# An eight-core RWKV layer: half of the weight loads go from GpSimd's DMA queue to ScalarE's, and a normalisation step from ScalarE to VectorE

## The chip, the cores and the metric

One Trainium2 chip, all eight cores, one program on each. The cores share no data: each takes 4096 of the 32768 tokens (two sequences of 16384, four cores on each) and holds a full copy of the weights. The metric is the time on the device of the slowest core, in microseconds (us). Two runs of the kernel before took 9396.57 and 9399.85 us (median 9398.21).

## The reference, cut to what matters

Every layer normalisation is over the 2048 channels of a token. `x` is 2 x 16384 x 2048.

```
x = x + layernorm(attn(layernorm(x)))
x = x + layernorm(ffn(layernorm(x)))

attn:  last = x shifted by one token
       k = (x*mk + last*(1-mk)) @ Wk.T      v, r in the same way with mv, mr
       wkv = decaying sums over the tokens of exp(k)*v and of exp(k), one over the other
       out = (wkv * sigmoid(r)) @ Wo.T
ffn:   y1 = x @ up + b_up + x @ la @ lb     up: 2048 x 8192, 4-bit numbers times a scale per 64
       y2 = relu(y1) @ down + ...           down: 8192 x 2048, in the same way
```

## The kernel before, in words

A core works in 8 blocks of 512 tokens (the loop on line 730). Ahead of them lies a preparation of some 1600 us: the weights are read, the 4-bit ones dequantised, transposed on TensorE and written to DRAM in bf16 (`wkt`, `wvt`, `wrt`, `wot`, `wut`, `wdt`), and a warm-up computes the state that the scan starts from.

A block has these stages, and in each the weights are streamed again from DRAM in pieces of 512 KB:

- **First norm** (`ln1`, line 714), for four tiles of 128 tokens: ScalarE sums the tile and its squares (lines 269, 272), VectorE and ScalarE turn the sums into mean and 1/std (VectorE's last step, line 294, writes -mean/std, `snb`), ScalarE writes the normalised tile `xn_tok` (line 717), and TensorE transposes it (line 306). `xn_tok` is one buffer: the next tile's sums use it as scratch, so the tiles go one after the other.
- **k, v and r** (`proj_chanmajor`, line 747, called by `kvr_proj`): 16 output tiles each, 16 matmuls of 128x512 per tile into one of 8 PSUM banks. Even tiles are copied out of PSUM by VectorE (line 778), odd ones by ScalarE (line 781). After every tile of v, `scan_part1` runs the scan of that tile, mostly on VectorE, with three ScalarE steps: exp (line 793), ln (line 830), exp (line 833). After every fourth tile of r, ScalarE takes the sigmoid of four tiles (line 844).
- **Output projection** (`proj_tokmajor`, line 586, with `wot`): four column groups `ec` of 64 matmuls, each with four weight pieces of 16 matmuls. ScalarE copies each group's four banks out (line 897).
- **Second norm** (lines 902 to 925): the same steps, with the apply on ScalarE at line 917.
- **Up** (lines 938 to 975): 64 output tiles, each 16 matmuls (line 959) and a small one (line 962), and then ScalarE's relu out of PSUM (line 972).
- **Down** (`proj_tokmajor` with `wdt`): first 64 small matmuls (line 985), then four groups of 260 matmuls with 16 weight pieces each, copied out by VectorE (line 1010). Then the last norm, and the store.

The order of the work is the order in which the program calls `p.emit`: each engine has one list, its instructions run in the order of their calls, and `emit` puts the needed semaphore waits in front of each. A DMA is an entry in the list of the engine that issues it. Weight pieces go to a ring of eight buffers `wh0` to `wh7` (`whalf`, line 573); a load waits until the piece that lay in its buffer eight loads ago has been used. Before the change the even pieces are issued by SyncE (SP), which does nothing but issue DMAs, and the odd ones by GpSimd (POOL), which has little else to do. Two lines say how that reads in the code of the up stage, and the emit of the relu stands behind the matmuls, later in the same turn of the loop:

```
                p.emit("y" if oc % 2 == 0 else "g",
                       lambda e, a=buf, o2=oc: e.dma_start(
```

Of the kernel before, what the change touches and what calls it, by code (L numbers as in the profile page):

```python
# [7 lines left out]
F32 = mybir.dt.float32  # L8
# [26 lines left out]
class Prog:  # L35
# [3 lines left out]
    def __init__(self):  # L39
        self.q = {e: [] for e in self.ENGS}  # L40
        semnames = (["st", "sv", "ss", "sg"] + ["sy%d" % i for i in range(8)]
                    + ["sgd%d" % i for i in range(6)])
        self.semnames = semnames
        self.cnt = {s: 0 for s in semnames}
        self.floor = {e: {} for e in self.ENGS}
        self.lw = {}
        self.lr = {}
        self.rr = {"y": 0, "g": 0}

    def emit(self, eng, fn, r=(), w=(), dma=False):  # L50
        if dma:
            if eng == "y":
                self.rr["y"] += 1
                sem = "sy%d" % (self.rr["y"] % 8)
            elif eng == "g":
                self.rr["g"] += 1
                sem = "sgd%d" % (self.rr["g"] % 6)
            else:
                raise ValueError(eng)
            inc = 16  # L60
        elif eng == "g":
            sem, inc = "sg", 1
        else:
            sem, inc = ENG_SEM[eng], 1
        waits = {}

        def need(s, c):
            if c > waits.get(s, 0):
                waits[s] = c

        if dma and self.cnt[sem] > 0:
            need(sem, self.cnt[sem])
        for k in r:
            x = self.lw.get(k)
            if x:
                need(*x)
        for k in w:
            x = self.lw.get(k)
            if x:
                need(*x)  # L80
            for s2, c2 in self.lr.get(k, {}).items():
                need(s2, c2)
        fl = self.floor[eng]
        waits = {s2: c2 for s2, c2 in waits.items() if c2 > fl.get(s2, 0)}
        for s2, c2 in waits.items():
            fl[s2] = c2
        self.cnt[sem] += inc
        cafter = self.cnt[sem]
        self.q[eng].append((waits, fn, sem, inc))
        for k in w:  # L90
            self.lw[k] = (sem, cafter)
            self.lr[k] = {}
        for k in r:
            self.lr.setdefault(k, {})[sem] = cafter
        return sem, cafter
# [5 lines left out]
def build_program(nblocks=NBLK, debug=False):  # L101
# [86 lines left out]
    SVAR, _ = sb("svar0", [TT, 8], F32)  # L188
    SSTD, _ = sb("sstd0", [TT, 8], F32)
    SRSTD, _ = sb("srstd0", [TT, 8], F32)  # L190
    SNB, _ = sb("snb", [TT, 8], F32)
    PSC = [sb("pscale%d" % i, [TT, 32], F32)[0] for i in range(2)]
    ONEB, _ = sb("onebf", [1, 512], BF16)
    PIN_I = [X[:, 0:D].bitcast(I32), X[:, D:2 * D].bitcast(I32)]
# [46 lines left out]
    def ln_stats3(src_ap, src_keys, junk_ap, junk_keys, c=0):  # L241
        ks = "%d" % c
        p.emit("s", lambda e, a=src_ap, j=junk_ap, cc=c: e.activation(
            out=j, in_=a, func=AF.Square, accum_out=SSQ[:, cc:cc + 1]),
            r=src_keys, w=list(junk_keys) + ["ssq" + ks])
        p.emit("v", lambda e, cc=c: e.tensor_scalar(
            out=SVAR[:, cc:cc + 1], in0=SSQ[:, cc:cc + 1], scalar1=1.0 / D, scalar2=EPS,
            op0=ALU.mult, op1=ALU.add), r=["ssq" + ks], w=["svar" + ks])
        p.emit("v", lambda e, cc=c: e.scalar_tensor_tensor(
            SMSQ[:, cc:cc + 1], SMEAN[:, cc:cc + 1], 1.0, SMEAN[:, cc:cc + 1],  # L250
            ALU.mult, ALU.mult), r=["smean" + ks], w=["smsq" + ks])
        p.emit("v", lambda e, cc=c: e.tensor_sub(
            SVAR[:, cc:cc + 1], SVAR[:, cc:cc + 1], SMSQ[:, cc:cc + 1]),
            r=["smsq" + ks], w=["svar" + ks])
        p.emit("s", lambda e, cc=c: e.activation(
            out=SSTD[:, cc:cc + 1], in_=SVAR[:, cc:cc + 1], func=AF.Ln),
            r=["svar" + ks], w=["sstd" + ks])
        p.emit("s", lambda e, cc=c: e.activation(
            out=SRSTD[:, cc:cc + 1], in_=SSTD[:, cc:cc + 1],
            func=AF.Exp, scale=NEGH[:, 0:1]),  # L260
            r=["sstd" + ks, "negh"], w=["srstd" + ks])
        p.emit("v", lambda e, cc=c: e.scalar_tensor_tensor(
            SNB[:, cc:cc + 1], SMEAN[:, cc:cc + 1], -1.0, SRSTD[:, cc:cc + 1],
            ALU.mult, ALU.mult),
            r=["smean" + ks, "srstd" + ks], w=["snb" + ks])

    def ln_stats(src_ap, src_keys, junk_ap, junk_keys, c=0):
        ks = "%d" % c
        p.emit("s", lambda e, a=src_ap, j=junk_ap, cc=c: e.activation(  # L269
            out=j, in_=a, func=AF.Identity, accum_out=SSUM[:, cc:cc + 1]),  # L270
            r=src_keys, w=list(junk_keys) + ["ssum" + ks])
        p.emit("s", lambda e, a=src_ap, j=junk_ap, cc=c: e.activation(
            out=j, in_=a, func=AF.Square, accum_out=SSQ[:, cc:cc + 1]),
            r=src_keys, w=list(junk_keys) + ["ssq" + ks])
        p.emit("v", lambda e, cc=c: e.tensor_scalar_mul(
            SMEAN[:, cc:cc + 1], SSUM[:, cc:cc + 1], 1.0 / D),
            r=["ssum" + ks], w=["smean" + ks])
        p.emit("v", lambda e, cc=c: e.scalar_tensor_tensor(
            SMSQ[:, cc:cc + 1], SSUM[:, cc:cc + 1], 1.0 / (D * D), SSUM[:, cc:cc + 1],
            ALU.mult, ALU.mult), r=["ssum" + ks], w=["smsq" + ks])  # L280
        p.emit("v", lambda e, cc=c: e.tensor_scalar(
            out=SVAR[:, cc:cc + 1], in0=SSQ[:, cc:cc + 1], scalar1=1.0 / D, scalar2=EPS,
            op0=ALU.mult, op1=ALU.add), r=["ssq" + ks], w=["svar" + ks])
        p.emit("v", lambda e, cc=c: e.tensor_sub(
            SVAR[:, cc:cc + 1], SVAR[:, cc:cc + 1], SMSQ[:, cc:cc + 1]),
            r=["smsq" + ks], w=["svar" + ks])
        p.emit("s", lambda e, cc=c: e.activation(
            out=SSTD[:, cc:cc + 1], in_=SVAR[:, cc:cc + 1], func=AF.Ln),
            r=["svar" + ks], w=["sstd" + ks])
        p.emit("s", lambda e, cc=c: e.activation(  # L290
            out=SRSTD[:, cc:cc + 1], in_=SSTD[:, cc:cc + 1],
            func=AF.Exp, scale=NEGH[:, 0:1]),
            r=["sstd" + ks, "negh"], w=["srstd" + ks])
        p.emit("v", lambda e, cc=c: e.scalar_tensor_tensor(
            SNB[:, cc:cc + 1], SMEAN[:, cc:cc + 1], -1.0, SRSTD[:, cc:cc + 1],
            ALU.mult, ALU.mult),
            r=["smean" + ks, "srstd" + ks], w=["snb" + ks])

    tg_alt = [0]

# [281 lines left out]
    def proj_tokmajor(lhs_fn, lhs_keys_fn, wsrc3d_fn, n_s, banks,  # L582
# [6 lines left out]
        def emit_load(hh):  # L589
            buf, bkey = whalf()  # L590
            bufs[hh * 4] = (buf, bkey)
            p.emit("y" if hh % 2 == 0 else "g",
                   lambda e, a=buf, s_=hh * 4: e.dma_start(  # L593
                out=a.rearrange("p (s c) -> p s c", s=4), in_=wsrc3d_fn(s_)),
                r=list(wkey_src), w=[bkey], dma=True)
# [118 lines left out]
    def ln1(t):  # L714
        xap = X[:, t * D:(t + 1) * D]
        ln_stats(xap, xkeys(t), XT, ["xn_tok"], c=t)
        p.emit("s", lambda e, a=xap, cc=t: e.activation(  # L717
            out=XT, in_=a, func=AF.Identity, scale=SRSTD[:, cc:cc + 1],
            bias=SNB[:, cc:cc + 1]),
            r=xkeys(t) + ["snb%d" % t, "srstd%d" % t], w=["xn_tok"])  # L720
        for g in range(4):
            dst = XN.rearrange("p (s c) -> p s c", s=ND, c=513)[:, g * 4:g * 4 + 4,
                                                               1 + t * TT:1 + (t + 1) * TT]
            transpose_group(XT[:, g * 512:(g + 1) * 512], ["xn_tok"], 4,
                            dst, ["XN%d" % (g * 4 + j) for j in range(4)])
# [4 lines left out]
    for b in range(nblocks):  # L730
# [16 lines left out]
        def proj_chanmajor(wsrcb, n_oc, rhs_fn, rhs_keys_sub, dst_fn, wkey_src,  # L747
                           evac=None, post_oc=None):
            for oc in range(n_oc):
                buf, bkey2 = whalf()  # L750
                p.emit("y" if oc % 2 == 0 else "g",
                       lambda e, a=buf, o2=oc: e.dma_start(
                    out=a[:, 0:ND * TT].rearrange("p (s c) -> p s c", s=ND),
                    in_=wsrcb[o2].rearrange("(s q) cc -> q s cc", q=TT)),
# [159 lines left out]
        for t in range(TBT):  # L914
            xap = X[:, t * D:(t + 1) * D]
            ln_stats3(xap, xkeys(t), XT, ["xn_tok"], c=t)
            p.emit("s", lambda e, a=xap, cc=t: e.activation(
                out=XT, in_=a, func=AF.Identity, scale=SRSTD[:, cc:cc + 1],
                bias=SNB[:, cc:cc + 1]),
                r=xkeys(t) + ["snb%d" % t, "srstd%d" % t], w=["xn_tok"])  # L920
            for g in range(4):
                dst = XN.rearrange("p (s c) -> p s c", s=ND, c=513)[:, g * 4:g * 4 + 4,
                                                                   1 + t * TT:1 + (t + 1) * TT]
# [14 lines left out]
        for hc4 in range(NHC):  # L938
# [5 lines left out]
            for j4 in range(4):  # L944
                oc = hc4 * 4 + j4
                buf, bkey2 = whalf()
                p.emit("y" if oc % 2 == 0 else "g",
                       lambda e, a=buf, o2=oc: e.dma_start(  # L948
                    out=a[:, 0:ND * TT].rearrange("p (s c) -> p s c", s=ND),
                    in_=wut[o2].rearrange("(s q) hh -> q s hh", q=TT)),  # L950
# [199 lines left out]
```

How the kernel before makes its waits and increments, by code:

```python
        @block.sync  # L1042
        def _(sync):
            eng_holder["y"] = sync
            for waits, fn, sem, inc in p.q["y"]:
                for s2, c2 in waits.items():
                    sync.wait_ge(sems[s2], c2)
                if fn is not None:
                    inst = fn(sync)
                    if inc:
                        inst.then_inc(sems[sem], inc)
# [1 line left out]
        @block.tensor  # L1053
        def _(tensor):
            for waits, fn, sem, inc in p.q["t"]:
                for s2, c2 in waits.items():
                    tensor.wait_ge(sems[s2], c2)
                if fn is not None:
                    inst = fn(tensor)
                    if inc:
                        inst.then_inc(sems[sem], inc)
# [1 line left out]
        @block.vector  # L1063
        def _(vector):
            for waits, fn, sem, inc in p.q["v"]:
                for s2, c2 in waits.items():
                    vector.wait_ge(sems[s2], c2)
                if fn is not None:
                    inst = fn(vector)
                    if inc:
                        inst.then_inc(sems[sem], inc)
# [1 line left out]
        @block.scalar  # L1073
        def _(scalar):
            for waits, fn, sem, inc in p.q["s"]:
                for s2, c2 in waits.items():
                    scalar.wait_ge(sems[s2], c2)
                if fn is not None:
                    inst = fn(scalar)
                    if inc:
                        inst.then_inc(sems[sem], inc)
```

## Time and profile before

| | us |
|---|---|
| median of two runs | 9398.21 |
| the profiled execution | 9390.89 |
| its span on the slowest core (core 1) | 9389.4 |
| spans of the eight cores | 9365.7 to 9389.4 |
| TensorE busy with matmuls | 6704.2 (71%) |
| VectorE busy | 2521.7 (27%) |
| ScalarE busy | 2023.4 (22%) |
| GpSimd busy | 1015.0 (11%) |

The profile is that of core 1. The granted TensorE clock is given as a share of 2.4 GHz: 1.00 is 2.4 GHz and 0.50 is 1.2 GHz, and over the whole span it was 0.847 on this core. The stretches named below are of one block (from about 3050 to 4048 us); the eight blocks are alike. A "wait" is idle time of an engine, put down to what came last before its next instruction. DMA-issuing instructions of SP are not counted as busy, those of GpSimd are.

### The profile page before, as it was taken

What the parts mean: (1) busy time and instruction counts of PE and PEld (TensorE: products, weight loads), DVE (VectorE), ACT (ScalarE), POOL (GpSimd) and SP (SyncE); (2) the same over time, 40 slices, a digit from 0 to 9 for tenths busy, and PEclk for the clock granted to TensorE, in tenths of its full rate; (3) what the DMA queues carried; (4) which work ended last, traced back from release to release, by engine and by line L of the source; (5) the groups of instructions that cost most, each with busy time, mean ns of one, the idle gap of its engine ahead of it and who ended that gap; (6) DMA issues with size and microseconds to landing.
All of it is one profiled execution on the core that took longest, in us unless ns stands there. A gap on an engine that the chain in (4) does not pass through costs nothing.

```text
span 9389.4 us, 85313 instructions; the slowest of 8 cores (9365.7 to 9389.4 us)
## 1 busy us (share of the span) xinstructions
PE 6704.2 (71%) x30502; PEld 3290.6 (35%) x30502; DVE 2521.7 (27%) x4093; ACT 2023.4 (22%) x2556; POOL 1015.0 (11%) x1037
## 2 busy tenths in 40 slices
PE   1444443569955996599658966796679667975798
PEld 1444443234422443244323432343234323432343
DVE  1333334620053005400440035102610261016201
ACT  2333332231023102220222022302221213111310
POOL 1111110001010101010101100110011000100010
PEclk9666666789977997799888988898889888987899
DMA  3777777336352644254434443454345434543354
GB/s 90 228 225 230 230 226 190 72 83 133 126 126 72 133 138 121 76 112 141 127 88 95 139 126 92 94 137 125 92 97 136 128 88 99 133 148 72 98 131 132
DMA packets 1368907, 1204.08 MB, mean 128 GB/s; under 512 B 1045753, under 2 KB 1212363, under 8 KB 1335601
## 3 DMA queue, kind: packets, MB, share of 16 engines
q1 hardware_dynamic: 1224338, 661.34, 27.3%
q0 software_dynamic: 144160, 537.29, 21.1%
q8 instruction: 257, 4.21, 0.2%
q14 instruction: 152, 1.25, 0.1%
HBM read 1063.91 MB, written 134.57 MB: 128 GB/s over the span
## 4 chain that ended last, share of the span: by engine, by line
PE 64%; DVE 17%; ACT 9%; issue 6%; DMA 2%; DVEq 0%; SPq 0%; ACTq 0%; POOL 0%; POOLq 0%
PE pbw L611 24%; PE pbw L959 20%; PE pbw L763 10%; PE pbw L497 5%; DVE Oar L482 3%; PE pbw L306 2%; ACT Xar L478 2%; PE pbw L962 2%; DVE scant L798 2%; DVE scant L802 2%; PE pbw L985 1%; DVE MXar L739 1%; DVE diff L736 1%; DVE scant L820 1%; ACT scant L833 1%
## 5 line engine op out<-in xcount | busy, mean ns | idle before, releaser
L959 PE MATMUL pbw<-XNar,wh 128*128 128x512 bf16 x8192 | 1875.9, 381 | 0.0
L763 PE MATMUL pbw<-MXar,wh 128*128 128x512 bf16 x4096 | 970.0, 402 | 702.5 <-DVE MXar L739 652.3
L611 PE MATMUL pbw<-wh,VRar 128*128 128x512 bf16 x6144 | 1333.0, 380 | 0.0
L959 PEld LDWEIGHTS pbw<-XNar,wh 128*128 128x128 bf16 x8192 | 760.1, 98 | 981.6 <-issue 117.5
L497 PE MATMUL pbw<-identf,Oar 128*128 128x128 f32 x2048 | 456.3, 416 | 754.2 <-DVE Oar L482 754.2
L611 PEld LDWEIGHTS pbw<-wh,VRar 128*128 128x128 bf16 x6144 | 597.8, 98 | 731.7 <-issue 13.6
L763 PEld LDWEIGHTS pbw<-MXar,wh 128*128 128x128 bf16 x4096 | 411.3, 101 | 1260.5 <-issue 824.5
L306 PE MATMUL pbw<-identf,xn_tok 128*128 128x128 f32 x1040 | 234.2, 419 | 855.3 <-ACT xn_tok L717 443.1
L497 PEld LDWEIGHTS pbw<-identf,Oar 128*128 128x128 f32 x2048 | 415.5, 225 | 790.2 <-issue 790.2
L989 DVE CAST l2e<-pbw 16x512 bf16<-16x512 f32 x8 | 5.4, 678 | 2118.7 <-PE pbw L985 2118.7
L763 PE MATMUL pbw<-VRar,wh 128*128 128x512 bf16 x2048 | 481.8, 399 | 123.8 <-ACT VRar L781 72.4
L1010 DVE COPY Oar<-pbw 128x512 f32<-128x512 f32 x128 | 79.5, 684 | 1737.3 <-PE pbw L1000 1737.3
L269 ACT ACTIVATE xn_tok<-Oar 128x2048 f32<-128x2048 f32 x64 | 121.8, 1904 | 1923.3 <-DVE Oar L1010 1923.3
L948 POOL DMA_DIRECT2D wh<-wut x256 | 294.4, 1150 | 2236.4 <-PE pbw L962 2051.4
L306 PEld LDWEIGHTS pbw<-identf,xn_tok 128*128 128x128 f32 x1040 | 211.8, 225 | 879.2 <-issue 879.2
L611 PE MATMUL pbw<-wh,MXar 128*128 128x512 bf16 x2048 | 447.3, 380 | 0.0
L611 PE MATMUL pbw<-wh,scant 128*128 128x512 bf16 x2048 | 447.3, 380 | 0.0
L482 DVE SCALAR_TENSOR_TENSOR Oar<-Xar 128x2048 f32<-128x2048 int32 x128 | 293.4, 2292 | 407.3 <-ACT Xar L478 407.3
L507 ACT CAST Oar<-pbw 128x1024 bf16<-128x1024 f32 x192 | 194.3, 1012 | 926.8 <-PE pbw L497 740.3
L593 POOL DMA_DIRECT2D wh<-wdt x256 | 191.8, 749 | 1749.6 <-PE pbw L611 1524.7
L972 ACT ACTIVATE VRar<-pbw,bupc 128x512 bf16<-128x512 f32 x256 | 175.9, 687 | 870.4 <-PE pbw L962 870.4
L763 PEld LDWEIGHTS pbw<-VRar,wh 128*128 128x128 bf16 x2048 | 206.0, 102 | 398.2 <-issue 182.9
(153 smaller groups left out, 5630.0 us busy)
## 6 DMA issues: line engine op xcount, KB each, us to landing
wh<-wut SPq DMA_DIRECT2D x256, 512.0 KB
wh<-wut POOLq DMA_DIRECT2D x256, 512.0 KB, 5.5
wh<-wdt SPq DMA_DIRECT2D x256, 512.0 KB
wh<-wdt POOLq DMA_DIRECT2D x256, 512.0 KB, 4.0
Xar<-wupq SPq DMA_DIRECT2D x64, 1024.0 KB
Xar<-wdnq SPq DMA_DIRECT2D x64, 1024.0 KB
wh<-wkt SPq DMA_DIRECT2D x80, 512.0 KB
wh<-wvt SPq DMA_DIRECT2D x80, 512.0 KB
```

What stands on the lines that cost most here:

```text
L306: last = e.transpose(bk[:, j * TT:(j + 1) * TT], a[:, j * TT:(j + 1) * TT], IDF)
L478: p.emit("s", lambda e, b=psc, d=sx: e.copy(out=d.rearrange("p (a b) -> p a b", a=32), in_=b.unsqueeze(2).broadcast_to([TT, 32, 64])), r=[ ...
L482: p.emit("v", lambda e, b=inb, s2=sx, d=dq: e.scalar_tensor_tensor(d, b, -7.5, s2, ALU.add, ALU.mult), r=ink + sxk, w=dqk)
L497: last = e.transpose(bk[:, j * TT:(j + 1) * TT], d[:, s * TT:(s + 1) * TT], IDF)
L507: p.emit("s", lambda e, gg=g, bk=wb, t=tb: e.copy(out=t.rearrange("p (s c) -> p s c", s=ND)[:, gg * 8:gg * 8 + 8, :], in_=bk[:, 0:8 * TT]. ...
L593: lambda e, a=buf, s_=hh * 4: e.dma_start(out=a.rearrange("p (s c) -> p s c", s=4), in_=wsrc3d_fn(s_)),
L611: li = e.matmul(PB[banks[t]][:], lhs_fn(ss, t), a, start=ff, stop=ll)
L763: li = e.matmul(PB[bk][:], a[:, s * TT:(s + 1) * TT], rhs_fn(s), start=(s == 0), stop=(s == ND - 1))
L798: p.emit("v", lambda e, ss=s: e.tensor_tensor_scan(SC["sc_sa"], LAM[:, ss:ss + 1].broadcast_to([TT, 512]), SC["sc_pv"], CA[:, ss:ss + 1], ...
L802: p.emit("v", lambda e, ss=s: e.tensor_tensor_scan(SC["sc_sb"], LAM[:, ss:ss + 1].broadcast_to([TT, 512]), SC["sc_p"], CB[:, ss:ss + 1], A ...
L948: lambda e, a=buf, o2=oc: e.dma_start(out=a[:, 0:ND * TT].rearrange("p (s c) -> p s c", s=ND), in_=wut[o2].rearrange("(s q) hh -> q s hh", ...
L959: li = e.matmul(PB[bk][:], a[:, s * TT:(s + 1) * TT], xnt(s), start=(s == 0), stop=False)
```

## The change

The odd weight pieces are issued by ScalarE's queue in place of GpSimd's, at all three places that load weights in the blocks (lines 592, 751 and 947), and ScalarE gets six DMA semaphores of its own. The apply of the norms on lines 717 and 917 goes from ScalarE (x/std + (-mean/std)) to VectorE ((x - mean)/std), and the VectorE step that wrote -mean/std goes. Everything else stays, the even pieces on SP among it. In the changed kernel line numbers are up to 5 lower.

```diff
@@ emit
+            elif eng == "s":
+                self.rr["s"] += 1
+                sem = "ssd%d" % (self.rr["s"] % 6)
@@ ln_stats and ln_stats3
-        p.emit("v", lambda e, cc=c: e.scalar_tensor_tensor(
-            SNB[:, cc:cc + 1], SMEAN[:, cc:cc + 1], -1.0, SRSTD[:, cc:cc + 1],
-            ALU.mult, ALU.mult),
-            r=["smean" + ks, "srstd" + ks], w=["snb" + ks])
@@ emit_load in proj_tokmajor
-            p.emit("y" if hh % 2 == 0 else "g",
+            p.emit("y" if hh % 2 == 0 else "s",
@@ ln1, and the same in the second norm
-        p.emit("s", lambda e, a=xap, cc=t: e.activation(
-            out=XT, in_=a, func=AF.Identity, scale=SRSTD[:, cc:cc + 1],
-            bias=SNB[:, cc:cc + 1]),
-            r=xkeys(t) + ["snb%d" % t, "srstd%d" % t], w=["xn_tok"])
+        p.emit("v", lambda e, a=xap, cc=t: e.tensor_scalar(
+            out=XT, in0=a, scalar1=SMEAN[:, cc:cc + 1], scalar2=SRSTD[:, cc:cc + 1],
+            op0=ALU.subtract, op1=ALU.mult),
+            r=xkeys(t) + ["smean%d" % t, "srstd%d" % t], w=["xn_tok"])
@@ proj_chanmajor, and the same in the up stage
-                p.emit("y" if oc % 2 == 0 else "g",
+                p.emit("y" if oc % 2 == 0 else "s",
```

The instruction lists of ScalarE show what this moves. First the start of the up stage in the kernel before, on ScalarE: the last transposed tiles of the norm are copied to `XNar`, then come the relus from the PSUM banks (`pbw0` is two banks), and nothing else.

```order
L316 CAST XNar<-pbw1 128x4x128
L316 CAST XNar<-pbw2 128x4x128
L972 ACTIVATE VRar<-pbw0,bupc 128x512 x2
L972 ACTIVATE VRar<-pbw1,bupc 128x512 x2
L972 ACTIVATE VRar<-pbw2,bupc 128x512 x2
```

The same place on ScalarE in the changed kernel; `wh1<-wut` is the load of an odd weight piece.

```order
L311 CAST XNar<-pbw1 128x4x128
L311 CAST XNar<-pbw2 128x4x128
L967 ACTIVATE VRar<-pbw0,bupc 128x512
L943 DMA wh1<-wut 128x16x128
L967 ACTIVATE VRar<-pbw0,bupc 128x512
L967 ACTIVATE VRar<-pbw1,bupc 128x512
L943 DMA wh3<-wut 128x16x128
```

The load of piece 1 now stands behind the relu of tile 0, and that of piece 3 behind the relu of tile 2; on GpSimd all 32 odd loads of the stage stood in a row with nothing between them.

The second place is the v stage on ScalarE, in the kernel before: the three scan steps of a tile (exp from `Oar`, ln, exp with `neg1`), and before those of an odd tile its copy out of PSUM.

```order
L793 ACTIVATE scant<-Oar 128x512
L830 ACTIVATE scant<-scant 128x512
L833 ACTIVATE scant<-scant,neg1 128x512
L781 CAST VRar<-pbw1 128x512
L793 ACTIVATE scant<-Oar 128x512
```

The same rows in the changed kernel.

```order
L788 ACTIVATE scant<-Oar 128x512
L825 ACTIVATE scant<-scant 128x512
L828 ACTIVATE scant<-scant,neg1 128x512
L747 DMA wh3<-wvt 128x16x128
L776 CAST VRar<-pbw1 128x512
L788 ACTIVATE scant<-Oar 128x512
```

The load of an odd piece of v now stands behind the last scan step of the even tile ahead of it, and the copy and the scan of the odd tile stand behind the load.

## Rows read from the trace of the kernel before

**Rows 1.** The page: busy time of TensorE, and the chain by engine.

```profile
PE 6704.2 (71%) x30502; PEld 3290.6 (35%) x30502; DVE 2521.7 (27%) x4093; ACT 2023.4 (22%) x2556; POOL 1015.0 (11%) x1037
PE 64%; DVE 17%; ACT 9%; issue 6%; DMA 2%; DVEq 0%; SPq 0%; ACTq 0%; POOL 0%; POOLq 0%
```

**Rows 2.** Windows of up, k, v, output projection: length, busy, clock, DMA share, GB/s.

```profile
3053.00:3303.00 250.00, 250.00 (x1088) 100.67 (x1086) 0.56 (x1) 43.28 (x63) 34.45 (x31) 1.00 0.63 134
...
3636.00:3693.00 57.00, 56.98 (x258) 25.54 (x259) 23.63 (x40) 5.21 (x9) 9.20 (x8) 0.98 0.63 140
3693.00:3840.00 147.00, 65.53 (x255) 26.43 (x253) 115.66 (x205) 31.92 (x53) 9.19 (x8) 0.72 0.27 61
...
3895.00:3951.00 56.00, 55.13 (x256) 24.75 (x254) 2.58 (x5) 9.40 (x16) 7.53 (x9) 1.00 0.56 151
```

**Rows 3.** Waits: engine, what for, from whom: total us, times, longest.

```profile
POOL wh L752 <- PE pbw L763: 2128.8, 160, 107.5
...
POOL wh L948 <- PE pbw L962: 2051.4, 224, 76.4
```

**Rows 4.** Line 948, the up stage's weight loads: durations in ns, landing in us.

```profile
L948 SPq DMA_DIRECT2D wh<-wut x256: 359/360/1864, 1990.0 to 9086.0; - x128
L948 POOL DMA_DIRECT2D wh<-wut x256: 1148/1148/1167, 1993.9 to 9085.7; - x128
...
DMA to landing us min/median/max: 5.1/5.5/8.8
```

**Rows 5.** Timeline of the up stage: start, us, instruction; brackets: idle before.

```profile
3099.35 0.38 PE L962 MATMUL pbw<-l1e,bupx 16*128 16x512 bf16 x1
...
3099.83 0.69 ACT L972 ACTIVATE VRar<-pbw,bupc 128x512 bf16<-128x512 f32 x1 [3.23 <-PE pbw L962]
```

**Rows 6.** Timeline near the start: a 32 KB load of SP and its user.

```profile
33.09 0.33 SPq L384 DMA_DIRECT2D tok<-uplb  x1
34.90 0.62 ACT L386 CAST tok<-tok 16x512 bf16<-16x512 f32 x1 [1.89 <-DMA tok<-uplb]
```

**Rows 7.** Timeline of the v stage: an even tile's scan ends, the odd one's begins.

```profile
3760.32 0.72 ACT L833 ACTIVATE scant<-scant,neg 128x512 f32<-128x512 f32 x1
3760.95 0.56 ACT L781 CAST VRar<-pbw 128x512 bf16<-128x512 f32 x1
...
3761.41 0.63 ACT L793 ACTIVATE scant<-Oar 128x512 f32<-128x512 f32 x1
...
3761.65 5.25 PE L763 MATMUL pbw<-VRar,wh 128*128 128x512 bf16 x16 [2.70 <-ACT VRar L781]
...
3762.94 0.69 DVE L796 TENSOR_TENSOR scant<-scant,VRar 128x512 f32<-128x512 f32 x1
...
3769.70 0.72 ACT L833 ACTIVATE scant<-scant,neg 128x512 f32<-128x512 f32 x1
```

**Rows 8.** Timeline of the v stage, TensorE alone: two tiles of 16 matmuls.

```profile
3733.26 3.61 PE L763 MATMUL pbw<-VRar,wh 128*128 128x512 bf16 x16 [1.67 <-DVE VRar L778]
3742.30 6.38 PE L763 MATMUL pbw<-VRar,wh 128*128 128x512 bf16 x16 [5.44 <-ACT VRar L781]
```

**Rows 9.** Timeline of ScalarE: copy and sigmoid in r, copies of the output projection.

```profile
3881.15 0.59 ACT L781 CAST VRar<-pbw 128x512 bf16<-128x512 f32 x1 [6.32 <-PE pbw L763]
3881.83 1.91 ACT L844 ACTIVATE VRar<-VRar 128x2048 bf16<-128x2048 bf16 x1
...
3908.78 2.05 ACT L897 COPY Oar<-pbw 128x512 f32<-128x512 f32 x4 [11.23 <-PE pbw L611]
```

**Rows 10.** Timeline of the first norm: 1/std, -mean/std, apply, transposes.

```profile
3605.70 0.29 ACT L290 ACTIVATE srstd<-sstd,negh 128x1 f32<-128x1 f32 x1
3606.10 0.16 DVE L294 SCALAR_TENSOR_TENSOR snb<-smean,srstd 128x1 f32<-128x1 f32 x1 [0.79 <-ACT srstd L290]
3606.41 2.09 ACT L717 ACTIVATE xn_tok<-Xar,snb,srstd 128x2048 f32<-128x2048 f32 x1 [0.41 <-DVE snb L294]
```

**Rows 11.** Line 906: VectorE's apply of another norm, durations min/median/max in ns.

```profile
L906 DVE TENSOR_SCALAR Oar<-Oar,smean,srstd x32: 1340/1342/1344, 2022.9 to 8820.8; 128x2048 f32<-128x2048 f32 x32
```

More of the change, by code:

```diff
@@ L41, in __init__ @@
         semnames = (["st", "sv", "ss", "sg"] + ["sy%d" % i for i in range(8)]
-                    + ["sgd%d" % i for i in range(6)])
+                    + ["sgd%d" % i for i in range(6)]
+                    + ["ssd%d" % i for i in range(6)])
         self.semnames = semnames
@@ L47, in __init__ @@
         self.lr = {}
-        self.rr = {"y": 0, "g": 0}
+        self.rr = {"y": 0, "g": 0, "s": 0}
     def emit(self, eng, fn, r=(), w=(), dma=False):
@@ L190, in build_program @@
     SRSTD, _ = sb("srstd0", [TT, 8], F32)
-    SNB, _ = sb("snb", [TT, 8], F32)
     PSC = [sb("pscale%d" % i, [TT, 32], F32)[0] for i in range(2)]
@@ L293, in ln_stats @@
             r=["sstd" + ks, "negh"], w=["srstd" + ks])
[L294 to L297, printed above, removed]
     tg_alt = [0]
@@ L916, in build_program @@
             ln_stats3(xap, xkeys(t), XT, ["xn_tok"], c=t)
[L917 to L920, printed above, removed]
+            p.emit("v", lambda e, a=xap, cc=t: e.tensor_scalar(
+                out=XT, in0=a, scalar1=SMEAN[:, cc:cc + 1], scalar2=SRSTD[:, cc:cc + 1],
+                op0=ALU.subtract, op1=ALU.mult),
+                r=xkeys(t) + ["smean%d" % t, "srstd%d" % t], w=["xn_tok"])
             for g in range(4):
@@ L946, in build_program @@
                 buf, bkey2 = whalf()
-                p.emit("y" if oc % 2 == 0 else "g",
+                p.emit("y" if oc % 2 == 0 else "s",
                        lambda e, a=buf, o2=oc: e.dma_start(
```

## The prediction

> **What bounds the kernel now.** I read the page's totals first [rows 1]. TensorE is busy 71% of the span and holds 64% of the chain of work that ended last; VectorE holds 17%, ScalarE 9%, DMA 2%, GpSimd nothing. So in most of the program the matmuls follow each other and everything else is hidden, the weight loads above all. The windows show it by stage [rows 2]: in the up stage TensorE is busy for all of 250 us at full clock (1.00), in k and in the output projection nearly so, while the DMA engines are busy 0.56 to 0.63 of the time. Only v is different: TensorE is busy 65.5 of 147 us at a mean clock of 0.72, and VectorE 115.7 us. There the scan sets the pace.
>
> The waits say why no load is ever late [rows 3]: GpSimd's loads wait for TensorE, over 2000 us in total in the up stage and as much in k, v and r. Those are waits for a free buffer of the ring: a load goes out the moment its buffer is free, eight pieces ahead of its use. That next to nothing else stands in this queue makes it possible.
>
> **The moved loads.** Per block 96 of them move: 32 of up, 32 of down, 24 of k, v and r, 8 of the output projection. What counts is no longer when their buffer is free but when ScalarE gets to them, and in four stages that is late.
>
> *How long a load takes.* Not shown: a 512 KB load from ScalarE. SP's small load of 32 KB reached its user 1.8 us after it began [rows 6], and a piece of up keeps all 16 DMA engines for 250 us x 0.63 / 64 = 2.5 us [rows 2]: together 4.3 us, an estimate for a piece alone. GpSimd's loads of the same pieces landed after 5.1, 5.5 and 8.8 us (least, median, most), of which the first 1.15 us are its own work [rows 4]; SP's issue takes 0.36 us and ScalarE's I put at the same, within the 4.3. In the up stage SP's load of a later even piece is released by the same matmul as ScalarE's odd one, so two pieces of 2.5 us share the engines: 4.3 us if ours goes first, 6.8 if both end together. I take 5.5 us there, which is also GpSimd's median, and 4.3 us elsewhere. The ends are 4.3 and 8.8 us.
>
> *Up.* The small matmul of an even tile ends at 3099.73, its relu starts 0.1 us later and takes 0.69 [rows 5]. The load of the next odd piece stands behind that relu, so it starts 0.8 us after the tile's end, lands 5.5 us later, and TensorE starts 0.1 us after that: 6.4 us idle before each odd tile, where there was none. The even tile behind it finds its piece, as SP's queue runs on ahead. Then the clock. In v, 16 matmuls took 3.61 us after 1.67 us of idling but 6.38 after 5.44 us, and 5.25 after 2.70 [rows 8, 7]. At 1.2 GHz a 512-column matmul takes 0.427 us and at 2.4 about 0.22, so after such a gap the engine ran at half clock for some 3.6 to 5.9 us, and lost half of that. I charge 2.4 us per gap (ends 1.8 and 2.95): 8.8 us per pair of tiles, 32 pairs, 282 us a block.
>
> *v.* The load of an odd piece stands behind the last scan step of the even tile, which ends at 3761.04; VectorE began the odd tile's scan at 3762.94, 1.9 us later [rows 7]. Now: load 4.3, TensorE's start 0.1, 16 matmuls at half clock 6.4, and, 0.1 us on, the copy and the exp of the odd tile 1.1 (from 3760.95 to 3762.04) and 0.1 to VectorE: 12.1 us. The eight odd tiles get 10.2 us later each: 82 us. Before, TensorE was ahead of the scan by the eight PSUM banks, so this cover is lost whole.
>
> *k.* ScalarE's only other work is the copy of the odd tiles, 0.6 us. The load of an odd piece is released by the copy of the odd tile before, 0.7 us after that tile, and the even tile between covers 3.5 us (57 us for 258 matmuls [rows 2], times 16). So 0.7 + 4.3 + 0.1 - 3.5 = 1.6 us per pair, seven times (the first load goes out early): 11 us. The clock held after 1.67 us of idling [rows 8], so I charge none.
>
> *r.* As in k four times, 6.4 us. Three times the sigmoid, 1.9 us [rows 9], stands ahead of the load as well: 3.6 us each, 10.8. The first odd load of r stands behind the whole scan of the last v tile: its scan starts at 12.1 in the clock of the v step above and its last step ends 7.5 us later (3762.94 to 3770.42 [rows 7]), at 19.6, so TensorE goes on at 24.0; it had ended the first r tile at 14.3. That is 9.7 us, and 2.4 for the clock. Sum 29 us.
>
> *Output projection.* A group's two odd loads stand behind the four copies of the group before, 2.05 us [rows 9]. A piece here keeps the DMA engines 1.9 us (0.56 of the 3.5 us that 512 KB take at 151 GB/s [rows 2]), so it lands after 3.7 us. 2.15 + 3.8 - 3.45 of cover by the first piece's matmuls = 2.5 us for three groups, and 2.7 (copy and sigmoid) + 3.8 - 3.45 = 3.0 for the first: 10.5 us.
>
> *Down.* Nothing stands between ScalarE's loads there, since VectorE copies out; the first two wait for the last relu, under the 64 small matmuls. I cost it at nothing; without that cover it would be one gap of 6.4 us a block. GpSimd's spared work costs and gives nothing, as no step of the chain is on it.
>
> The Trainium skill speaks otherwise (DMA: Bandwidth & Descriptors, "Issuing engines are not separate DMA queues"): issuing on several engines only saves the sequencer's issue time, "usually small relative to the DMA itself". By that rule the move would be free and only the norm below would count, the first rival. The trace bears the rule out for the transfer and has no row against it; it says nothing of what stands ahead of a load in a queue.
>
> **The norm.** 1/std is there at 3605.99, the -mean/std step and the apply end at 3608.50 [rows 10], and TensorE waits for them. VectorE can start when the removed step did, 3606.10, and its like on line 906 takes 1.34 us [rows 11]: 3607.44, so 1.06 us earlier. ScalarE's own 2.09 us go, and the next tile's sums still wait for the transposes, so nothing more is won. Eight tiles a block: -8.5 us. The ends are 0 (VectorE late) and twice as much.
>
> **The sum.** 282 + 82 + 11 + 29 + 10.5 - 8.5 = 406 us a block, eight blocks: 3248 us on the profiled execution's 9391, which lies 0.08% under the median: 12,640 us.
>
> **The rivals.**
> - *The loads are not held* (not slower). If ScalarE's queue let the loads out as their buffers came free, as GpSimd's did, only the norm would count: 9391 - 8 x 8.5 = 9323 us. It decides where a load goes out at least two tiles (7.8 us) before its use. Against it: the copy on line 781 at 3760.95 [rows 7], for which TensorE idled 2.70 us, came only after the scan step ahead of it had run. ScalarE takes its list in order.
> - *The load goes out beside the instruction ahead of it.* A DMA needs ScalarE's queue and not its arithmetic, so it may start when the relu, copy, sigmoid or scan step ahead starts. With 4.3 us per load and the smaller clock loss: up 32 x (0.1 + 4.3 + 0.1 + 1.8) = 202, v 8 x 8.35 = 67 (0.7 us earlier, matmuls 5.25), k 7 x 1.0, r 10.8 + 4 x 1.0 + 3 x 1.6 = 20 (first gap 9.0 + 1.8), output projection 1.1 + 3 x 0.45 = 2.5, norm -8.5: 290 a block, 11,710 us. For it: steps of ScalarE overlap by 0.1 us [rows 7]. No row shows a DMA on ScalarE. The Trainium skill (TensorE: Matmul & The Clock Gate, "Architectural detail: the array is 16× 32×32, not 1× 128×128") gives ScalarE a strict-FIFO queue 8 deep ahead of the engine, which speaks for this rival; no run here shows it.
> - *The loads are slower.* At 8.8 us in the up stage, where two hardware queues now meet, and 5.5 elsewhere: up 32 x (0.8 + 8.8 + 0.1 + 2.95) = 405, and with 1.2 us (1.8 in the output projection) more per late load v 8 x 11.4 = 91, k 7 x 2.8 = 20, r 39, output projection 18, norm -8.5: 564 a block, 13,900 us. For it: GpSimd's worst landing. Against it: its median and least are close together, 5.5 and 5.1 [rows 4], and the DMA engines have 0.37 of the stage free.
>
> **How the numbers follow.** The forecast 0.60, loads beside the instruction ahead 0.20, slower loads 0.15, loads not held 0.04, other 0.01. The range from 11,500 to 13,900 us takes in the middle three and leaves out the ends of the last. A measurement of this kernel can tell about 2% from no change; the first rival's -0.7% counts as the same. Faster 0.01, same 0.04, slower 0.95.
>
> **What would show it.** Right: in the up stage TensorE waits for the DMA of `wh` before every odd tile, some 6 us, 256 times, at a mean clock well under 1.00; ScalarE's loads come 0 to 0.8 us behind the relu's start; v grows from 147 to some 230 us; the down stage keeps its length. Wrong: no idle time of TensorE for `wh`, or a down stage that is longer too, or gaps in which the load had long landed.

## The result, and the profile after

The changed kernel is slower: it takes 12,138 to 12,213 us, and its time stands to that of the kernel before as 1.295 to 1 (95% interval 1.291 to 1.2985). The profiled execution took 12,161.64 us, with a span of 12,160.1 on the slowest core, 2771 us more than before. Many runs on these chips, of the kernel before too, had one die (cores 0 to 3 or 4 to 7) or both at a lower clock; all comparisons leave those out, and where too few whole runs were left for an interval, the dies that kept the clock stand in their place, each with the median span of its four cores.

The forecast was slower, 12,640 us within 11,500 to 13,900. Direction and place were right. The loss is some 15% smaller than forecast: 2771 us, where 3249 were forecast.

The page first: busy time, the DMA queues, and the chain that ended last. They answer to [rows 1].

```profile
PE 7416.0 (61%) x30502; PEld 3454.8 (28%) x30502; DVE 2597.8 (21%) x4028; ACT 1899.2 (16%) x2492; POOL 262.4 (2%) x269
...
q1 hardware_dynamic: 1224338, 661.34, 20.7%
q10 hardware_dynamic: 1093632, 402.70, 13.8%
q0 software_dynamic: 33568, 134.58, 3.7%
...
PE 53%; DMA 21%; DVE 12%; ACT 8%; issue 5%; DVEq 0%; SPq 0%; ACTq 0%; POOLq 0%; POOL 0%
```

DMA held 2% of the chain and now holds 21%: 0.21 x 12,160 is some 2550 us in which the chain waited for a load to land. A queue that was not there before, q10, carries the 403 MB of the moved loads. TensorE runs the same 30,502 matmuls but is busy 712 us longer with them; the filled gap below shows this to be the clock's part.

The waits of TensorE for the weight loads, none of which existed in the blocks before, where GpSimd's loads waited for TensorE [rows 3]. Columns: engine and line, what for and from whom, total us, times, longest.

```profile
PE pbw L954 <- DMA wh<-wut: 1370.0, 256, 8.9
PE pbw L758 <- DMA wh<-wvt: 1173.0, 64, 19.5
...
PE pbw L758 <- DMA wh<-wrt: 162.5, 64, 9.9
```

256 is every odd tile of up (32 in each of eight blocks), 64 every odd tile of v and of r. The v waits are long, but most of each is the scan's own time; the window tells what they cost. The windows of one block (length, busy times, then granted clock, DMA share, GB/s), in the order up, down, k, v, r, output projection:

```profile
3519.00:4014.00 495.00, 320.77 (x1089) 118.08 (x1088) 0.68 (x1) 43.35 (x63) 0.00 (x0) 0.80 0.35 69
4029.00:4254.00 225.00, 225.00 (x1041) 100.96 (x1040) 8.12 (x13) 0.00 (x0) 0.00 (x0) 1.00 0.42 131
4343.00:4407.00 64.00, 55.70 (x245) 23.82 (x245) 23.61 (x40) 4.10 (x7) 0.00 (x0) 0.97 0.55 124
4407.00:4627.00 220.00, 73.12 (x257) 28.35 (x256) 116.64 (x205) 32.87 (x53) 0.00 (x0) 0.67 0.17 38
4627.00:4704.00 77.00, 58.17 (x257) 24.79 (x256) 19.00 (x31) 13.59 (x15) 0.00 (x0) 0.93 0.46 109
4704.00:4765.00 61.00, 56.35 (x259) 24.85 (x257) 2.58 (x5) 8.66 (x14) 0.00 (x0) 1.00 0.48 138
```

Two windows of the kernel before that belong beside these, down and r:

```profile
3318.00:3544.00 226.00, 225.59 (x1042) 100.90 (x1040) 8.44 (x14) 0.00 (x0) 20.96 (x28) 1.00 0.41 131
...
3840.00:3894.00 54.00, 53.33 (x241) 23.89 (x242) 19.34 (x32) 12.35 (x13) 6.86 (x7) 0.97 0.55 140
```

Against the windows before [rows 2], up grew by 245 us, v by 73, k by 7 and the output projection by 5, and r by 23. Down, whose loads moved as well, kept its length: from its first large matmul to its last matmul are 225.4 us in both traces, at full clock. The growth is 353 us a block; less some 8 for the norm, 345, and eight times that is 2760 of the 2771 us.

Two pairs of tiles in the up stage, on TensorE and ScalarE, show how a gap comes about (start, us, instruction; brackets: idle before and what ended it):

```profile
3522.60 0.38 PE L957 MATMUL pbw<-l1e,bupx 16*128 16x512 bf16 x1
3523.08 0.69 ACT L967 ACTIVATE VRar<-pbw,bupc 128x512 bf16<-128x512 f32 x1 [8.62 <-PE pbw L957]
3523.15 0.37 ACTq L943 DMA_DIRECT2D wh<-wut  x1
...
3527.48 5.32 PE L954 MATMUL pbw<-XNar,wh 128*128 128x512 bf16 x16 [4.50 <-DMA wh<-wut]
...
3532.74 0.38 PE L957 MATMUL pbw<-l1e,bupx 16*128 16x512 bf16 x1
...
3537.13 0.69 ACT L967 ACTIVATE VRar<-pbw,bupc 128x512 bf16<-128x512 f32 x1 [3.23 <-PE pbw L957]
3537.20 0.37 ACTq L943 DMA_DIRECT2D wh<-wut  x1
...
3541.45 5.22 PE L954 MATMUL pbw<-XNar,wh 128*128 128x512 bf16 x16 [4.42 <-DMA wh<-wut]
```

The even tile ends at 3522.98, ScalarE's relu starts 0.10 us later, and its DMA 0.07 us after the relu's start, not after its end. TensorE then waits 4.50 us for the piece, and its 16 matmuls take 5.32 us where they took 3.66. In the rest of the stage every second gap is about a microsecond longer than these two, and over the 256 gaps the mean wait is 5.35 us. Line 954's busy time is 2444.2 us, and its line 959 of the page before had 1875.9: 568 us, 2.2 us per gap.

How long the loads of up take from issue to landing, on line 943 (durations in ns, landing in us; least, median, most), to be read with [rows 4]:

```profile
L943 SPq DMA_DIRECT2D wh<-wut x256: 359/360/2803, 2113.3 to 11821.4; - x128
L943 ACTq DMA_DIRECT2D wh<-wut x256: 366/366/398, 2212.3 to 11875.1; - x128
...
DMA to landing us min/median/max: 4.0/5.2/8.5
```

And the v stage, at the end of an even tile's scan, as [rows 7]:

```profile
4447.79 0.72 ACT L828 ACTIVATE scant<-scant,neg 128x512 f32<-128x512 f32 x1
4447.86 0.37 ACTq L747 DMA_DIRECT2D wh<-wvt  x1
...
4452.25 8.06 PE L758 MATMUL pbw<-VRar,wh 128*128 128x512 bf16 x28 [19.04 <-DMA wh<-wvt]
...
4457.82 0.59 ACT L776 CAST VRar<-pbw 128x512 bf16<-128x512 f32 x1 [9.30 <-PE pbw L758]
4458.30 0.63 ACT L788 ACTIVATE scant<-Oar 128x512 f32<-128x512 f32 x1
4459.04 0.69 DVE L791 TENSOR_TENSOR scant<-scant,VRar 128x512 f32<-128x512 f32 x1 [8.54 <-ACT scant L788]
```

The chain of the forecast, link by link: last scan step, load, matmuls, copy, exp, and only then VectorE, which had idled 8.54 us. From the end of the scan step (4448.51) to VectorE's start are 10.5 us, 8.6 more than before.

The norm, as [rows 10]:

```profile
4281.27 0.29 ACT L289 ACTIVATE srstd<-sstd,negh 128x1 f32<-128x1 f32 x1
4281.67 1.34 DVE L712 TENSOR_SCALAR xn_tok<-Xar,smean,srstd 128x2048 f32<-128x2048 f32 x1 [0.79 <-ACT srstd L289]
```

From 1/std (4281.56) to the end of the apply are 1.45 us; before they were 2.51. The gain is 1.06 us per tile, as forecast.

### The profile page after: what moved, and what is told of

It is laid out like the page before. It is cut to its first block, busy times and chain, and to the rows that moved or that the text cites. A ratio compares the mean times of both kernels' runs of the same rounds, so it can differ in the third digit from the quotient of the medians.

```text
span 12160.1 us, 84520 instructions; the slowest of 8 cores (12101.5 to 12160.1 us)
## 1 busy us (share of the span) xinstructions
PE 7416.0 (61%) x30502; PEld 3454.8 (28%) x30502; DVE 2597.8 (21%) x4028; ACT 1899.2 (16%) x2492; POOL 262.4 (2%) x269
## 4 chain that ended last, share of the span: by engine, by line
PE 53%; DMA 21%; DVE 12%; ACT 8%; issue 5%; DVEq 0%; SPq 0%; ACTq 0%; POOLq 0%; POOL 0%
PE pbw L954 20%; PE pbw L606 17%; DMA wh<-wut 10%; PE pbw L758 7%; PE pbw L492 3%; DMA wh<-wrt 2%; DMA wh<-wvt 2%; DMA wh<-wkt 2%; DVE Oar L477 2%; PE pbw L301 2%; ACT Xar L473 2%; ACT xn_tok L271 2%; ACT xn_tok L268 2%; PE pbw L957 1%; DVE scant L793 1%
## 5 line engine op out<-in xcount | busy, mean ns | idle before, releaser
L954 PE MATMUL pbw<-XNar,wh 128*128 128x512 bf16 x8192 | 2444.2, 464 | 1370.0 <-DMA wh<-wut 1370.0
L954 PEld LDWEIGHTS pbw<-XNar,wh 128*128 128x128 bf16 x8192 | 901.3, 115 | 2796.0 <-issue 2273.2
L758 PE MATMUL pbw<-VRar,wh 128*128 128x512 bf16 x2048 | 574.9, 450 | 1173.0 <-DMA wh<-wvt 1173.0
L497 DVE CAST Oar<-pbw 128x1024 bf16<-128x1024 f32 x192 | 235.1, 1225 | 432.6 <-PE pbw L492 338.6
L606 PEld LDWEIGHTS pbw<-wh,MXar 128*128 128x128 bf16 x2048 | 200.4, 98 | 241.7
```

Of the source, the lines that this page charges most:

```text
L497: p.emit("v", lambda e, gg=g, bk=wb, t=tb: e.tensor_copy(t.rearrange("p (s c) -> p s c", s=ND)[:, gg * 8:gg * 8 + 8, :], bk[:, 0:8 * TT].r ...
L606: li = e.matmul(PB[banks[t]][:], lhs_fn(ss, t), a, start=ff, stop=ll)
L758: li = e.matmul(PB[bk][:], a[:, s * TT:(s + 1) * TT], rhs_fn(s), start=(s == 0), stop=(s == ND - 1))
L954: li = e.matmul(PB[bk][:], a[:, s * TT:(s + 1) * TT], xnt(s), start=(s == 0), stop=False)
```

## The experiments

The theory: the whole slowdown comes from the place of the loads in ScalarE's list. The rivals: the VectorE apply costs something; a load from ScalarE's queue is slower wherever it stands, or two hardware queues hinder each other; the matmuls after a gap are slow for another reason than the clock.

### Loads back on GpSimd, the norm alone

```diff
-            p.emit("y" if hh % 2 == 0 else "s",
+            p.emit("y" if hh % 2 == 0 else "g",
```

and the same at the two other places.

> The changed kernel with the odd loads given back to GpSimd's queue; the norm's apply stays on VectorE. Theory A (all of the slowdown is the place of the loads in ScalarE's list): the loads are hidden again and only the norm's gain is left, 64 tiles x 1.0 us in the changed kernel's trace, so 9390 - 64 = about 9326 us, ratio 0.993. Theory B (the VectorE apply costs something too, since VectorE is the pacing engine of v): 9390 us or above, ratio 1.00 or more.

Measured: two times of 9345 and 9354 us, with 9380 for the shortest of before beside them; there are too few for an interval. I ran the same kernel again:

> The same kernel as the first experiment (odd loads on GpSimd, the norm's apply on VectorE), again, as that one's comparison came out unclear: its two shortest times were 9345 and 9354 us against 9380 for the shortest of before. Theory A: 9326 us by the trace's 1.0 us per tile; by those two times some 40 us less than before, ratio 0.993 to 0.997. Theory B (the gain is not there): 1.00.

Measured: the profiled execution took 9354.59 us, its cores 9304 to 9353; the shortest of before beside it was 9388. Again no interval. Against the span of 9389.4 us before, the slowest core gained 36 us. Dies give more (for these kernels those with a mean granted clock of 0.845 or above): the 15 of both series lie from 9312 to 9334 us (middle 9325), and the 28 of the kernel before that ran beside the experiments from 9363 to 9398 us (middle 9374). That is 48 us less, without overlap, so theory B is not what is seen. It is also less than the 64 us of theory A, and no run shows why. All the slowdown is gone, so all of it came with the loads.

### Loads on ScalarE, the norm back

The other half: the kernel before with nothing changed but the loads.

```diff
-            p.emit("y" if hh % 2 == 0 else "g",
+            p.emit("y" if hh % 2 == 0 else "s",
```

> The kernel before with the odd loads on ScalarE and nothing else: the norm's apply is back on ScalarE. If the two parts of the change add up, 12150 + 64 x 1.0 = about 12215 us, ratio 1.30. If the apply on ScalarE also held the next loads, or VectorE's apply delays the scan, it lies more than 30 us from that.

Measured: two times, 12,192 and 12,274 us, ratio 1.3034 (1.285 to 1.322). They lie 23 us under and 59 us over the 12,215, and the interval is too wide to decide on 30 us. Dies (0.79 or above) decide it better: three lie at 12,168 to 12,174 us (middle 12,171), and 13 of the changed kernel at 12,112 to 12,149 us (middle 12,125). So the norm is worth 46 us with the loads late, as it was worth 48 us with the loads hidden. The two parts add up.

### Only the up stage on ScalarE

```diff
 # proj_tokmajor, proj_chanmajor
-                p.emit("y" if oc % 2 == 0 else "s",
+                p.emit("y" if oc % 2 == 0 else "g",
```

> The changed kernel with only the up stage's odd loads on ScalarE, all other odd loads back on GpSimd. By the lengths of the stages in the changed kernel's trace, up grew from 250 to 495 us a block: 9326 + 8 x 245 = about 11290 us, ratio 1.202, and v, k, r and output projection at their lengths of before. If the stages act on each other (the late loads of one filling the ring of the next), it lies more than 100 us away from that.

Measured: 11,268 to 11,297 us, ratio 1.201 (1.197 to 1.205), within 25 us of the sum. Of all the waits for `wh` in the blocks only one row is left:

```profile
PE pbw L954 <- DMA wh<-wut: 1382.5, 256, 7.6
```

By dies (eight, 11,255 to 11,278 us, middle 11,268) up alone makes 1942 of the 2800 us by which the changed kernel's 12,125 lies above the 9325 of the loads back on GpSimd. The 857 us that are left are eight times 107, and the windows of v, k, r and output projection had grown by 108 us together. So the stages hardly act on each other: what a stage loses comes from its own late loads.

### The same loads, four tiles earlier in the program

The loads stay on SP and ScalarE. Only the place of the call moves, so that ScalarE comes to them four tiles before their use:

```diff
-            for oc in range(n_oc):
-                buf, bkey2 = whalf()
-                p.emit("y" if oc % 2 == 0 else "s", ...
+            got = [load(oc) for oc in range(4)]
+            for oc in range(n_oc):
+                if oc + 4 < n_oc:
+                    got.append(load(oc + 4))
+                buf, bkey2 = got[oc]
```

and the same in the up stage; `load` is the old emit.

> The changed kernel with the loads of k, v, r and up written four tiles earlier in the program, still on SP and ScalarE; the output projection is as it was. Theory A (the place in ScalarE's list): the gaps go, except the first odd load of r, which still stands behind the last scan step of v (some 7 us a block), and the output projection's (4.6 us a block in the changed kernel): 9326 + 8 x 12 = about 9420 us, ratio 1.003. Theory B (a load on ScalarE's queue is a slower load, or the two hardware queues hinder each other, wherever it stands): TensorE still waits for loads and the time stays above 10500 us.

Measured: 9446 to 9472 us, ratio 1.0069 (1.004 to 1.0097). Theory A named 9420. The waits that are left:

```profile
PE pbw L765 <- DMA wh<-wvt: 416.9, 51, 11.1
...
PE pbw L765 <- DMA wh<-wrt: 76.5, 8, 10.5
...
PE pbw L606 <- DMA wh<-wot: 27.6, 32, 2.1
```

None is left in up and k. The eight waits in r are the named one, 9.6 us a block where I had put 7, and the output projection's 27.6 us are 3.5 a block, where I had put 4.6. These two rows make 104 us; by dies (ten, middle 9437) the kernel lies 112 us above the one with the loads back on GpSimd. So the 417 us of waiting in v are no loss that the total shows; that the scan sets the pace there I argue and have not tested. A load of up even lands later here, 6.5 us after its issue in the median, and nothing waits for it. So it is not that a load on ScalarE's queue is too slow: where it stands decides. Some 2700 us hang on four tiles' distance in the source.

### Every load on SP

```diff
-                p.emit("y" if oc % 2 == 0 else "s",
+                p.emit("y",
```

> The changed kernel with every weight load on SP, odd and even. Theory A (a queue with nothing else in it hides the loads, whichever it is): as with GpSimd, about 9335 us, ratio 0.993 to 0.997; SP's issue takes 0.36 us and a piece 2.5 us of the DMA engines, a tile of up 3.9 us. Theory B (one hardware queue cannot feed the stage, or two queues are needed for the rate): TensorE waits for loads in up, and the time lies above 9500 us.

> The kernel with every weight load on SP and the norm's apply on VectorE, again, for an interval: its profiled execution took 9324 us against 9388 for the shortest of before. If the norm's gain of 1.0 us for each of 64 tiles is all that is left, ratio 0.993 (some 65 us less than before); if that one time was chance, 1.00.

Measured: the first time 9323.76 us in one execution, its cores 9303 to 9322; the second time no whole execution can be compared (the shortest took 9533 us, and before at its shortest 9384), but three dies can. On the slowest core of the first are 9322.2 us against 9389.4, 67 us less. By dies, seven of both times lie from 9303 to 9327 us (middle 9307) and the 28 of before from 9363 to 9398 us (middle 9374): 66 us less, which is the 64 us of the norm. No wait for `wh` is left in the blocks. One queue feeds both halves of the weights, and a second one is not needed for the rate. It is the shortest of all that ran, 0.7% under the kernel before.

### All loads of the up stage on ScalarE

```diff
-                p.emit("y" if oc % 2 == 0 else "s",
+                p.emit("s",
```

> The changed kernel with all loads of the up stage on ScalarE, even and odd, so that no load of SP shares the DMA engines with them. Theory A (a load goes out beside the relu ahead of it, and the odd loads' 5.2 us against 4.1 in k, v and r come from SP's load beside them): 64 gaps a block of some 4.5 us each, landing 4.1 us, at 2.2 to 3.0 us of clock loss: up = 250 + 64 x 7 = about 700 us a block, 12150 + 8 x 205 = about 13800 us. Theory B (a load of up takes 5.2 us by itself): gaps of 5.4 us, about 14250 us.

Measured: 13,471 us, in one execution. The wait for the pieces, in the list of waits:

```profile
PE pbw L954 <- DMA wh<-wut: 2371.2, 504, 6.3
```

The landing of those on line 943, from that line's own view (us):

```profile
DMA to landing us min/median/max: 4.0/4.2/5.9
```

A gap before nearly every tile, 4.70 us in the mean, and a landing of 4.2 us: as in k, v and r (4.1) and unlike the 5.2 us of the changed kernel. With no weight load of SP beside it a piece of up is as quick as any, so the microsecond came with SP's loads, as theory A has it; that the two share the DMA engines is the likely reason, and no run shows it apart. The total is 330 us under the 13,800, as the tiles lost less at half clock than I had put:

```profile
3678.93 5.32 PE L954 MATMUL pbw<-XNar,wh 128*128 128x512 bf16 x16 [4.45 <-DMA wh<-wut]
3684.18 0.39 PE L957 MATMUL pbw<-l1e,bupx 16*128 16x512 bf16 x1
3688.90 5.71 PE L954 MATMUL pbw<-XNar,wh 128*128 128x512 bf16 x16 [4.34 <-DMA wh<-wut]
```

5.3 to 5.7 us for 16 matmuls against 3.66 is 1.7 to 2.1 us, not 2.2 to 3.0. Over the stage it is 1.75 us per gap: line 954 is busy 2758.8 us, and was 1875.9 before, for 504 gaps.

### The gap filled with useless matmuls

Before each odd tile of up TensorE gets 20 matmuls more, into the bank that the tile overwrites:

```diff
+                if oc % 2 == 1:
+                    def ffn(e, bk=bank):
+                        li = None
+                        for s in range(20):
+                            li = e.matmul(PB[bk][:], AUPB[:, 0:TT], xnt(s % ND),
+                                          start=True, stop=True)
+                        return li
+                    p.emit("t", ffn, ...
```

> The changed kernel with 20 useless matmuls of 128x512 before each odd tile of the up stage, into the bank that the tile then overwrites; nothing is left out. Clock theory (after each gap TensorE ran at half clock and lost 2.2 us): the gap of 5.3 us is filled with some 4.3 us of work, the clock stays near 1.00, the wait for the load stays in length, and each pair of tiles gets some 2.2 us shorter: 256 x 2.2 = 563 us less than the changed kernel's 12150, about 11590 us. If the lost time after a gap is not the clock's (the load still landing, say), the added work changes nothing or makes it slower: 12150 us or more.

Measured: 11,868 to 12,611 us. In the profile whole stages show a granted clock near 0.81, so I read stretches apart by it. Core 7, in one up stage at 0.99 and in another at 0.81 (the windows are not the stages' exact lengths):

```profile
3400.00:3830.00 430.00, 398.53 (x1738) 163.07 (x1737) 2.06 (x3) 44.00 (x65) 0.00 (x0) 0.99 0.40 79
8560.00:9060.00 500.00, 490.11 (x1802) 185.46 (x1801) 0.68 (x1) 39.19 (x57) 0.00 (x0) 0.81 0.35 79
```

and the first pairs of tiles of the first of them, on TensorE:

```profile
3406.46 3.66 PE L963 MATMUL pbw<-XNar,wh 128*128 128x512 bf16 x16
...
3410.37 4.54 PE L952 MATMUL pbw<-XNar,aupb 128*128 128x512 bf16 x20
3415.06 3.65 PE L963 MATMUL pbw<-XNar,wh 128*128 128x512 bf16 x16
...
3422.87 4.54 PE L952 MATMUL pbw<-XNar,aupb 128*128 128x512 bf16 x20
...
3829.85 3.65 PE L963 MATMUL pbw<-XNar,wh 128*128 128x512 bf16 x16 [1.69 <-DMA wh<-wut]
```

At full clock the stage lasts from 3406.5 to 3833.9, 427 us against 495 with empty gaps, and an odd tile behind a filled gap takes 3.65 us. That is 68 us a block, where 2.2 us for 32 pairs are 70. Every second filled gap still ends in a wait, as on the last line, and the tile behind it runs at full clock all the same. More work made the stage shorter; the loss behind a gap was the clock's.

This profile's total, 12,378 us, does not show it, as both dies sat at 0.81 in other stages. By dies (0.85 or above), three of other executions took 11,593, 11,610 and 11,613 us, some 515 us less than the changed kernel's 12,125 and near the 11,590 of the clock theory. That is 2.0 us for each of the 256 gaps. The next experiment asked what the 0.81 comes of.

> As the filled gap, but the 20 useless matmuls have a weight tile of zeros. With the first filling the granted clock in the up stage was 0.82, steadily, in place of a change between 0.50 and 1.00, and no wait for a load was left. If that level comes of what the matmuls switch, zeros keep the clock nearer 1.00: some 13.3 us per pair of tiles in place of 15.0, 32 x 8 of them, so about 11590 us. If it comes of TensorE being busy without a pause, it stays at 0.82 and the time near the first filling's shortest, 11870 us.

```diff
-                            li = e.matmul(PB[bk][:], AUPB[:, 0:TT], xnt(s % ND),
+                            li = e.matmul(PB[bk][:], ZW, xnt(s % ND),
```

`ZW` is a tile of zeros. Inconclusive: the shortest time is 11,816 us. By dies, two took 11,588 and 11,596 us, as with the first filling. Whole stretches near 0.81 come with zeros too: core 3 of the profile had 1.00 from 3410 to 3830 us and 0.81 from 7310 to 7700. The kernel with the loads back on GpSimd shows that level as well (0.81 from 5100 to 5300 us on core 0 of its first profile), so the filling is not its cause. What is, no run shows.

## Why the prediction was right or wrong

The step on which all rested held: ScalarE comes to a load when it has come through its list to it, and four stages have something standing there. The experiment with the loads four tiles earlier moves the place of the calls, and some 2700 of the 2771 us go. The stage that I had at nothing, down, stayed at nothing. The norm's 1.06 us per tile is in the trace to the hundredth, though the times, by dies, show 48, 46 and 66 us where 68 were named.

One step of the mechanism failed, and with it several sizes, all to the same side:

- **"The load of the next odd piece stands behind that relu, so it starts 0.8 us after the tile's end."** It starts 0.17 us after it (3522.98 to 3523.15), beside the relu. This is the step that was wrong and not only a size: the load waits until the instruction ahead is released, and not until it is done. I had this as a rival, at 0.20. In up, v and r the DMA goes out some 0.07 to 0.11 us after the instruction ahead of it has started. In the output projection, where the load stands behind four copies, it goes out at 4721.05, before the second of them starts (rows below). The Trainium skill gives ScalarE a strict first-in, first-out queue, 8 deep, ahead of the engine (TensorE: Matmul & The Clock Gate, "Architectural detail: the array is 16× 32×32, not 1× 128×128"). The trace agrees in that three copies still stood ahead of the engine when the DMA went out; how deep the queue is, no run here shows.
- **Landing 5.5 us in up and 4.3 elsewhere.** 5.2 and 4.1 in the median. The reason for the two values held in part: without SP's loads a piece of up lands after 4.2, but those do not come one beside each of ScalarE's (last section). So it is partly luck that 5.5 came so near. Together with the first point the gap was 5.35 us for the 6.4 of the forecast. Times 256 that is 270 us, the largest part of the error.
- **2.4 us of clock per gap.** 2.2. The mechanism is shown by the filled gap. The difference makes 50 us.
- **v, 10.2 us per odd tile.** 8.6: the load 0.65 us earlier, and the matmuls in 5.4 us (4452.25 to the copy at 4457.82, less 0.1) where I took 6.4. By the window, which grew by 73 us and not by 82, that is 9 us a block, 72 in all.
- **r 29, output projection 10.5, k 11.** 23, 5 and 7: the sigmoid, the four copies and the copy of the odd tile hold no load back while they run, by the first point. Some 15 us a block, 124 in all.

The rows of the output projection that the first point rests on:

```profile
4720.85 0.59 ACT L892 COPY Oar<-pbw 128x512 f32<-128x512 f32 x1 [13.59 <-PE pbw L606]
4721.05 0.37 ACTq L588 DMA_DIRECT2D wh<-wot  x1
4721.33 0.59 ACT L892 COPY Oar<-pbw 128x512 f32<-128x512 f32 x1
```

The sizes add up to some 516 us, 38 more than the 478 between forecast and span; these 38 are not traced. The time fell between the forecast and the rival "beside the instruction ahead" (11,710), and 27 us nearer to the rival. That one had the start of the load right, and the landing in up and part of the clock wrong.

By the Trainium skill (DMA: Bandwidth & Descriptors, "Issuing engines are not separate DMA queues") issuing from several engines only saves the time to issue, and I had read that as a move that is free. The runs agree for the transfer: SP alone feeds both halves with no wait left. The price of this change lies elsewhere, in the instructions that stand ahead of a load in its issuer's list.

## What to carry to other kernels

Here a DMA on a compute engine's queue left when that engine's list came to it, so what counted was less the engine than the distance in the program between the load and its use: four tiles of distance were worth some 2700 us, and the choice between SP, GpSimd and ScalarE with that distance 130 us, 1.4% (9307, 9325 and 9437 us by dies). Before moving a load, write down what stands ahead of it in the new list and when that is released; if it waits for the very work that the load should run ahead of, the prefetch is gone: the ring of eight buffers did not help here. And charge a gap on TensorE twice, once for its length and once for the half clock behind it: here 5.35 and 2.2 us.

## What the runs showed of the hardware that I had not expected

- A DMA on ScalarE's queue starts about 0.07 us after the start of an ACTIVATE ahead of it, and its issue is over (0.37 us) while that one still computes. Behind four copies it went out before the second of them had started.
- Useless matmuls in the gaps made a stage 68 us shorter (427 for 495 us), as TensorE stayed at 2.4 GHz, and the whole kernel some 515 us shorter by dies.
- Besides the clock's two levels, stretches of hundreds of us are granted 0.81 to 0.82; weights of zeros in the filling did not remove it. What sets it is open.
- In the changed kernel's up stage the gaps alternate between some 4.7 and 5.7 us for much of the stage, and SP's own list shows why. Once in four tiles SP loads a small piece (`bupx`, line 936), which waits for the tile that last used its buffer. Two weight loads stand behind it and so go out together, and the load of ScalarE that comes 3.7 us later lands late. The next one has no load of SP near it. With ScalarE issuing all loads of up, the gaps do not alternate (4.3 to 4.7).

```profile
3547.06 0.24 SPq L936 DMA_DIRECT2D bupx<-bupxd  x1
3547.41 1.81 SPq L943 DMA_DIRECT2D wh<-wut  x2
...
3556.55 6.18 PE L954 MATMUL pbw<-XNar,wh 128*128 128x512 bf16 x16 [5.65 <-DMA wh<-wut]
...
3571.67 5.32 PE L954 MATMUL pbw<-XNar,wh 128*128 128x512 bf16 x16 [4.71 <-DMA wh<-wut]
...
3577.74 1.81 SPq L943 DMA_DIRECT2D wh<-wut  x2
```
